# Value projections behind the second query head, high weight parts on ScalarE, and another order of steps in layer 1's attention

### Which function is being tuned?

```python
def _L1_attn_ref(hidden_states, wq, wk, wv, wo):
    q = (hidden_states @ wq.T).reshape(bsz, q_len, H, HD).transpose(0, 2, 1, 3)
    k = (hidden_states @ wk.T).reshape(bsz, q_len, KV, HD).transpose(0, 2, 1, 3)
    v = (hidden_states @ wv.T).reshape(bsz, q_len, KV, HD).transpose(0, 2, 1, 3)
    q = q * cos + _rotate_half(q) * sin
    k = k * cos + _rotate_half(k) * sin
    scores = jnp.einsum('bhqd,bhkd->bhqk', q, jnp.repeat(k, GROUPS, axis=1)) / math.sqrt(HD)
    scores = scores * scale + causal      # scale by key and query position
    probs = jax.nn.softmax(scores, axis=-1)
    attn = jnp.einsum('bhqk,bhkd->bhqd', probs, jnp.repeat(v, GROUPS, axis=1))
    return attn.transpose(0, 2, 1, 3).reshape(bsz, q_len, H * HD) @ wo.T

x = x + _L1_attn_ref(xn, ...) + _L1_ffn_ref(xn, ...)
```

### What does the change do?

Three things: (1) The projections of a group go in the order keys, first two query heads, values, last two query heads (`SEQUENCE`), and the weight chunks are loaded in that order; the low part of the values becomes a step of its own, `vlow`. (2) The high part of each weight chunk is copied by ScalarE, and GpSimd only subtracts. (3) `ORDER` is another one, SyncE's lag falls from 7 to 3, and three tiles are cleared by GpSimd in place of VectorE.

```diff
--- before.py
+++ after.py
@@ -1119,15 +1119,15 @@
 
 
 ORDER = """
-av0 wo0 qk8 low4 low5 qk9 low6 av1 low7 av2 wo1 av3 qk10 qk11 qk12 av4 av5 low8 av6 wo2 wo3 av7 low9 low10 qk13 low11
-qk14 qk15 av8 qk16 av9 qk17 low12 low13 low14 av10 out0 av11 av12 av13 low15 low16 out1 qk18 av14 av15 w0 low17 av16
-qk19 av17 qk20 av18 qk21 low18 low19 av19 w1 qk22 out2 av20 low20 qk23 av21 low21 out3 qk24 low22 av22 qk25 av23 qk26
-av24 low23 av25 qk27 av26 qk28 av27 w2 qk29 av28 qk30 low24 qk31 low25 low26 av29 proj0 low27 proj1 w3 out4 out5 av30
-low28 low29 av31 av32 av33 av34 proj2 low30 low31 proj3 proj4 proj5 av35 av36 av37 av38 av39 w4 proj6 proj7 qknext0 w5
-proj8 vturn0 proj9 qknext1 qknext2 proj10 proj11 lownext0 qknext3 lownext1 qknext4 out6 lownext2 lownext3 out7 qknext5
-qknext6 qknext7
+av0 av1 qk8 wo0 low4 low5 low6 wo1 av2 qk9 qk10 qk11 low7 av3 av4 wo2 low8 av5 low9 qk12 qk13 low10 low11 wo3 av6 av7
+qk14 qk15 low12 qk16 av8 av9 qk17 w0 low13 low14 av10 low15 av11 low16 out0 qk18 av12 out1 low17 av13 av14 qk19 av15 w1
+av16 qk20 av17 qk21 av18 av19 out2 low18 av20 qk22 low19 av21 qk23 low20 av22 low21 qk24 low22 qk25 out3 qk26 qk27
+low23 qk28 w2 av23 av24 av25 low24 low25 low26 av26 av27 qk29 qk30 qk31 av28 low27 av29 proj0 proj1 low28 low29 low30
+out4 out5 w3 low31 av30 av31 av32 proj4 av33 proj5 av34 av35 av36 proj6 av37 av38 w4 av39 w5 proj7 proj2 proj3 qknext0
+proj8 vlow0 proj9 qknext1 qknext2 out6 vturn0 proj10 proj11 lownext0 qknext3 lownext1 qknext4 out7 lownext2 qknext5
+qknext6 qknext7 lownext3
 """
-ACT_LAG, DVE_LAG, POOL_LAG, SP_LAG = 2, 2, 2, 7
+ACT_LAG, DVE_LAG, POOL_LAG, SP_LAG = 2, 2, 2, 3
 
 
 def steps_of(order):
@@ -1138,7 +1138,7 @@
 
 
 STEPS = list(steps_of(ORDER))
-AHEAD_KINDS = ("w", "proj", "vturn", "qknext", "lownext")
+AHEAD_KINDS = ("w", "proj", "vlow", "vturn", "qknext", "lownext")
 
 
 def group_steps(more):
@@ -1149,7 +1149,21 @@
 def first_steps():
 
     first_chunks = [("w", c) for c in range(W_RING)]
-    return first_chunks + [s for s in STEPS if s[0] in AHEAD_KINDS and s not in first_chunks]
+    steps = []
+    for s in STEPS:
+        if s[0] in AHEAD_KINDS and s not in first_chunks:
+            steps.append(s)
+            if s[0] == "proj" and s[1] >= 4 and s[1] % NB:
+                steps += [("pause", 0)] * (max(ACT_LAG, DVE_LAG) - 1)
+    return first_chunks + steps
+
+
+SEQUENCE = (0, 2, 3, 1, 4, 5)
+
+
+def nth(f):
+
+    return NB * SEQUENCE.index(f // NB) + f % NB
 
 
 def bank_user(s):
@@ -1361,7 +1375,7 @@
             def load(c, g, k):
 
                 r = k % RAW_RING
-                src = a["w1"][g, c] if c < NCHUNK else a["wo1"][g, c - NCHUNK]
+                src = a["w1"][g, SEQUENCE[c]] if c < NCHUNK else a["wo1"][g, c - NCHUNK]
                 sp.dma_start(raw[:, r, :], src).then_inc(raw_in[r], 16)
 
             for c in range(RAW_RING):
@@ -1476,6 +1490,7 @@
                 if isinstance(g, int) and f == 0:
                     pe.wait_ge(norm.low_ready, ST // NB)
                 ring_free("proj", f, g)
+                c = SEQUENCE.index(c)
                 if b == 0:
                     pe.wait_ge(w_split, g * CHUNKS + (c + 1))
                 for d in range(DT):
@@ -1546,6 +1561,15 @@
         @block.scalar
         def _(act):
             norm.scalar_sqrt(nc, act, False)
+
+            def high_weights(i, gg):
+
+                act.wait_ge(raw_in[i % RAW_RING], gg * (8 * CHUNKS) + 16 * (i // RAW_RING + 1))
+                act.wait_ge(proj_filled, gg * NFILL + max(0, NB * (i - W_RING + 1)))
+                nc.scalar.activation(wh[:, i % W_RING, :], raw[:, i % RAW_RING, :], ACT.Copy).then_inc(w_high, 1)
+
+            for c in range(RAW_RING):
+                high_weights(c, 0)
             norm.scalar_high(nc, act)
 
             def swap(f, gg):
@@ -1590,6 +1614,14 @@
                         nc.scalar.activation(oth[:, ab, 2 * p:2 * p + 2, :], ring_bank("av", j)[:, 0:2 * P].rearrange("p (h q) -> p h q", h=2),
                                              ACT.Copy, scale=vback[:, 1:2].bitcast(F32)).then_inc(o_high, 1)
 
+                elif kind == "w" and not (isinstance(g, int) and i < RAW_RING):
+                    high_weights(i, g + 1)
+                elif kind == "wo":
+                    k = NCHUNK + i
+                    act.wait_ge(raw_in[k % RAW_RING], g * (8 * CHUNKS) + 16 * (k // RAW_RING + 1))
+                    act.wait_ge(y_added, g * NTOK + 1)
+                    nc.scalar.activation(woh[:, i, :], raw[:, k % RAW_RING, :], ACT.Copy).then_inc(w_high, 1)
+
             def late_step(s, g):
                 kind, n = s
                 if kind in ("qk", "qknext"):
@@ -1612,9 +1644,6 @@
             dve.sem_inc(y_added, 1)
             dve.sem_inc(o_low, 1)
             dve.sem_inc(av_unit, 1)
-            nc.vector.memset(k0h[:].bitcast(F32), 0.0).then_inc(cleared, 1)
-            nc.vector.memset(k0l[:].bitcast(F32), 0.0).then_inc(cleared, 1)
-            nc.vector.memset(keep["araw"][:, 2 * DT + FT - 1, :], 0.0).then_inc(cleared, 1)
             norm.vector(nc, dve, None)
             dve.wait_ge(norm.xn_ready, ST)
             dve.wait_ge(const_in, 64)
@@ -1624,7 +1653,7 @@
                 gg = g + 1
                 r = f if f < 2 else f - 2
                 c = HD1 ** -0.5 if f >= 4 else 1.0
-                dve.wait_ge(proj_filled, gg * NFILL + (f + 1))
+                dve.wait_ge(proj_filled, gg * NFILL + (nth(f) + 1))
                 if r >= 2 or not isinstance(gg, int):
                     dve.wait_ge(kq_ready, gg * 10 + (r - 1))
                 cols = slice(f % NB * BLK, (f % NB + 1) * BLK)
@@ -1640,7 +1669,7 @@
 
             def largest(b, gg):
 
-                dve.wait_ge(proj_filled, gg * NFILL + (3 + b))
+                dve.wait_ge(proj_filled, gg * NFILL + (nth(2 + b) + 1))
                 nc.vector.tensor_reduce(vmax[:, b:b + 1], proj_bank(2 + b), AX.X, ALU.max, apply_absolute_value=True).then_inc(v_step, 1)
 
             def power_of_two(gg):
@@ -1666,10 +1695,10 @@
             def step(s, g):
                 kind, i = s
                 if kind == "proj" and i not in (2, 3):
-                    if i == 4:
-                        low_v(0, g + 1)
-                        low_v(1, g + 1)
                     rope(i, g)
+                elif kind == "vlow":
+                    low_v(0, g + 1)
+                    low_v(1, g + 1)
                 elif kind == "proj":
                     gg = g + 1
                     largest(i - 2, gg)
@@ -1730,9 +1759,8 @@
 
             def split(src, high, low, n):
 
+                pool.wait_ge(w_high, n)
                 pool.sem_inc(waited, 1)
-                nc.gpsimd.tensor_scalar(high, src, 1.0, 1.0, ALU.mult, ALU.mult).then_inc(w_high, 1)
-                pool.wait_ge(w_high, n)
                 nc.gpsimd.tensor_tensor(low, src, high.bitcast(F32), ALU.subtract).then_inc(w_split, 1)
 
             def half(f, gg):
@@ -1771,17 +1799,9 @@
                 kind, i = s
                 gg = g + 1
                 if kind == "w":
-                    pool.wait_ge(raw_in[i % RAW_RING], gg * (8 * CHUNKS) + 16 * (i // RAW_RING + 1))
-
-                    if i >= W_RING:
-                        pool.wait_ge(proj_filled, gg * NFILL + NB * (i - W_RING + 1))
-                    else:
-                        pool.wait_ge(proj_filled, gg * NFILL)
                     split(raw[:, i % RAW_RING, :], wh[:, i % W_RING, :], wl[:, i % W_RING, :], gg * CHUNKS + (i + 1))
                 elif kind == "wo":
                     k = NCHUNK + i
-                    pool.wait_ge(raw_in[k % RAW_RING], g * (8 * CHUNKS) + 16 * (k // RAW_RING + 1))
-                    pool.wait_ge(y_added, g * NTOK + 1)
                     split(raw[:, k % RAW_RING, :], woh[:, i, :], wol[:, i, :], g * CHUNKS + (k + 1))
                 elif kind == "proj" and i not in (2, 3):
                     half(i, gg)
@@ -1802,6 +1822,9 @@
                 pool.wait_ge(kq_ready, KV1 * 10)
                 nc.gpsimd.memset(keep["rot"][0:RROWS, 0:2 * BEGIN], 0.0).then_inc(cleared, 1)
 
+            nc.gpsimd.memset(k0h[:].bitcast(F32), 0.0).then_inc(cleared, 1)
+            nc.gpsimd.memset(k0l[:].bitcast(F32), 0.0).then_inc(cleared, 1)
+            nc.gpsimd.memset(keep["araw"][:, 2 * DT + FT - 1, :], 0.0).then_inc(cleared, 1)
             pool.wait_ge(cleared, 3)
             walk(pool, step, POOL_LAG, late_step, clear_low_rank)
 
```

### What does the profiler show before the change?

One profiled execution on the slowest core, in us unless ns is written; L12 is line 12 of the kernel. 1 busy time (PEld: TensorE's weight loads), 2 busy tenths in 40 slices (PEclk: granted clock), 3 DMA queues, 4 the chain that ended last, 5 costly groups with the idle time before them and its releaser, 6 DMA issues. The chain is left out here.

```text
span 1671.3 us, 29693 instructions
## 1 busy us (share of the span) xinstructions
PE 1486.8 (89%) x9743; PEld 1100.1 (66%) x9743; DVE 1134.8 (68%) x1867; ACT 690.2 (41%) x1387; POOL 950.1 (57%) x808
## 2 busy tenths in 40 slices
PE   5788999999767997997998988988988988789999
PEld 4443444447556876876876866866867866578887
DVE  6887788604548759769759768768768778553233
ACT  4434556681243443443343353344343443232221
POOL 4087999800266666666666666666576575153341
PEclk9999999999898999999999999999999999989999
DMA  6440000000226626526527527527527527522101
GB/s 132 58 75 2 2 2 3 2 2 13 62 42 131 119 57 133 118 51 137 120 44 142 117 47 149 109 52 146 104 53 149 99 53 142 116 61 63 38 15 51
DMA packets 356000, 125.87 MB, mean 75 GB/s; under 512 B 331757, under 2 KB 338125, under 8 KB 355901
## 3 DMA queue, kind: packets, MB, share of 16 engines
q1 hardware_dynamic: 355922, 124.83, 36.7%
HBM read 37.56 MB, written 2.10 MB: 24 GB/s over the span
## 5 line engine op out<-in xcount | busy, mean ns | idle before, releaser
L1796 POOL TENSOR_SCALAR ph<-pexp,rinv 128x1024 f16<-128x1024 f32 (+7 forms) x256 | 230.7, 913 | 204.6 <-DVE rinv L1723 204.6
L1603 ACT ACTIVATE pexp<-ps,negm 128x768 f32<-128x768 f32 (+3 forms) x224 | 177.7, 794 | 244.2 <-DVE negm L1686 242.1
L1697 DVE SCALAR_TENSOR_TENSOR pexp<-pexp,rinv,ph 128x1024 f16<-128x1024 f32 (+7 forms) x256 | 253.6, 998 | 11.9 <-POOL ph L1796 6.1
L72 PE MATMUL ps<-xth,wh 128*128 128x512 f32 (+1 forms) x552 | 222.2, 402 | 5.1 <-POOL wl L2175 2.1
L72 PE MATMUL ps<-kth,qth 128*128 128x512 f32 (+2 forms) x352 | 144.1, 409 | 91.0 <-POOL qtl L1767 50.8
L74 PE MATMUL ps<-xth,wl 128*128 128x512 f32 (+1 forms) x552 | 217.7, 394 | 0.0
L73 PE MATMUL ps<-xtl,wh 128*128 128x512 f32 (+1 forms) x552 | 217.4, 394 | 0.0
L1686 DVE TENSOR_REDUCE negm<-ps 128x1 f32<-128x768 f32 (+3 forms) x224 | 181.7, 817 | 37.1 <-PE ps L1504 36.7
L72 PE MATMUL ps<-pth,vh 128*128 128x256 f16 x576 | 158.1, 275 | 11.8 <-DMA ptl<-pexp 11.8
L1746 POOL TENSOR_TENSOR rot<-rot,raw 128x512 f32<-128x512 f32 x80 | 113.9, 1429 | 92.8 <-ACT rot L1560 80.9
L719 ACT ACTIVATE pt<-ps 128x512 f32<-128x512 f32 x226 | 131.3, 597 | 72.8 <-PE ps L510 46.6
(11 more groups left out here) (228 smaller groups left out, 3349.1 us busy)
## 6 DMA issues: line engine op xcount, KB each, us to landing
raw<-in_w SPq DMA_DIRECT2D x48, 256.0 KB, 2.8
raw<-in_wo SPq DMA_DIRECT2D x32, 256.0 KB, 2.7
qstack<-qpart SPq DMA_DIRECT2D x40, 128.0 KB, 5.3
raw<-in_gate_main SPq DMA_DIRECT2D x10, 256.0 KB, 2.6
raw<-in_up_main SPq DMA_DIRECT2D x10, 256.0 KB, 2.8
raw<-in_down_main SPq DMA_DIRECT2D x10, 256.0 KB, 2.6
resid<-in_x SPq DMA_DIRECT2D x4, 512.0 KB, 5.2
pth<-ph SPq DMA_TRANSPOSE x128, 3.5
```

The lines of the kernel that those rows point to most:

```text
L72: pe.matmul(out, lh, rh, start=first, stop=False)
L1603: nc.scalar.activation(of_head(pexp, n), src, ACT.Exp, bias=negm[:, n:n + 1], accum_out=rowsum[:, n:n + 1]).then_inc(exp_ready, 1)
L1697: nc.vector.scalar_tensor_tensor(out=low_of_head(i), in0=of_head(pexp, i), scalar=rinv[:, i:i + 1], in1=of_head(ph, i), op0=ALU.mult, op1= ...
L1796: nc.gpsimd.tensor_scalar(of_head(ph, m), of_head(pexp, m), rinv[:, m:m + 1], 1.0, ALU.mult, ALU.mult).then_inc(ph_ready, 1)
```

### How long did it take before?

| what | before |
|---|---|
| median of 3 runs | 1674.4 us (1673.59 to 1675.1) |
| the profiled execution | 1673.05 us, span 1671.3 us |
| TensorE busy | 1486.8 us, 89% |
| VectorE busy | 1134.8 us, 68% |
| GpSimd busy | 950.1 us, 57% |
| ScalarE busy | 690.2 us, 41% |
| one stretch of the loop, 680 to 800 us: TensorE, VectorE, GpSimd, ScalarE busy | 108.14, 90.86, 77.21, 51.33 us of 120 |

### Faster or slower?

Run time went down by 1.7%.

The changed kernel takes 1646.44 us (median of four runs, 1643.14 to 1651.08) where the kernel before took 1674.75 us beside it. The ratio is 0.9834, with a 95% interval of 0.9808 to 0.9860: 28.3 us, or 1.7%, faster. The forecast was 1649 us.

What follows compares the result with a forecast made beforehand. TensorE's idle time in layer 1's eight-group attention loop, about 88 us, bounded any gain. Gains of 20 us (query wait), 3 us (exponentials) and 2 us (start) gave 1674.4 - 25 = 1649.4, rounded to 1649 us, range 1620 to 1674.

Steps and rivals of the forecast that it cites:

- The wait of the second head's scores on its low query part: First query wait of each group in layer 1's attention loop, 2.49 us; claimed to go, 8 x 2.5 = 20 us.
- VectorE's chain: Values' maxima and scale, which VectorE runs before finishing the sum for proj7; estimated 6 us against 7.4 us of matmuls.
- 5.5 us of matmuls: Two value projections, 12 matmuls each about 0.23 us apart, put between proj7 and qknext1 as filler against the 2.49 us wait.
- The wait of the fourth head's scores: Second query wait of each group, 2.63 us; claimed to keep its place, counted as zero gain.
- Three us from the waits on exponentials: TensorE's waits for ScalarE's exponentials in the eight-group loop, four or five a group; 3 us counted as gained.
- Two us for the start: Start of layer 1, where VectorE no longer clears three tiles; 2 us counted as gained.
- the risk: Ten ScalarE copies a group delay exponentials, query wait stays: 22 us lost, 1696 us; slower by over 0.2% given 0.13.

### Why was the prediction right in its sum, and wrong in its parts?

The time, 1646.4 us, lies 2.6 us from the forecast of 1649 us. The main cause of the gain is a pair: the value projections behind the second query head, and a new order of the steps in the middle of each group, which keeps the transposes of the probabilities covered without those projections. With the value move alone in the old order the kernel took 1671.42 us against 1671.13 us, no change; with only the middle of the changed kernel put back in its old order it took 1687.64 us, a ratio of 1.0083 in place of 0.9834, 0.0249 or about 42 us worse. With the first steps put back instead, it took 1642.19 us, no loss; with both put back 1667.81 us (0.9969), so that beside the old first steps the middle is worth 0.0158, about 26 us. Without the copies the changed kernel took 1652.67 us against 1673.11 us: 20.4 us of the gain do not need them. What the new middle would bring without the value move was not measured by itself.

**The wait of the second head's scores on its low query part goes, 8 x 2.5 = 20 us: right as a wait, wrong as time.** It went: query waits fell from 50.8 to 30.5 us, 20.3 us, and the part is ready 1.85 us early; the prediction, with 6 us for VectorE's chain against 7.4 us of matmuls behind `proj3`, had left 1.4 us. But the step "that wait should go: 20 us" is the one that failed. Moved alone in the old order, the projections took away 17.6 us of query waits in the stretch from 515 to 1425 us and gave back 10.0 us on exponentials and 10.6 us on transposes. The prediction counted 5.5 us of matmuls where they arrive and not where they are taken from: they had stood between `av34` and `av35`, and without them `av38` waited 1.28 us for its transposes. The changed kernel makes all low parts `low28` to `low31` before `av30`, puts two output projections among them, and sets the query projections singly between the `av` steps; there no such wait is left.

**The wait of the fourth head's scores keeps its size, counted as zero: nearly.** It grew from 2.63 to 3.09 us, about 4 us in eight groups. It is 3.1 us in all seven kernels with the new last steps, which take the output projection `out6` from in front of it, and 2.6 us in the three with the old ones.

**Three us from the waits on exponentials: mis-sized, and with the wrong name.** They fell by 30.4 us, while the waits on transposes, which the sum left out, rose by 19.2 us; net 11.2 us. Part of that is an exchange that brings nothing: with the first steps back in their old order, exponentials are at 30.0 us and transposes at 9.8 us, in place of 5.4 and 31.0 us, and the kernel is as fast. One chain (maximum, exponential, probabilities, transposes) follows the last scores of a group, and the order of the first steps says at which link TensorE meets it, though not always at the same price: with `qk12` alone put ahead of `av5`, transposes fell by 22.6 us and exponentials rose by 26.6 us, and the kernel took 1661.0 us (0.9947).

**Two us for the start, where VectorE no longer clears three tiles: not shown.** The long query wait at the start of the loop (8.39 us before, 8.20 us after) ends at 503.43 us in place of 505.35 us, but that lead of 1.9 us is what is left of a larger one from layer 0. VectorE's first operation in layer 1, before and changed:

```profile
434.35 0.27 DVE L1615 MEMSET k0h<- 128x256 f32 x1 [3.48 <-PEq L202]
```

```profile
429.97 0.64 DVE L139 BATCH_NORM_AGGREGATE l_mv<-stats 128x2 f32<-128x6 f32 x8 [3.21 <-PEq L202]
```

The three clears end at 434.92 us, so they last 0.6 us together. In the kernel with `qk12` put ahead of `av5`, which is the same up to the loop, this operation starts at 436.57 us. So the change does not make this lead of 4.4 us, and what the clearing is worth stays open.

**The copies on ScalarE: taken for the risk, 22 us to lose; they gained.** With the copies alone the kernel took 1655.49 us against 1671.13 us, 0.9901 (0.9863 to 0.9939). The waits on exponentials did not grow, they fell from 39.8 to 29.8 us: ScalarE, busy 41% before, had the room, and a small operation of VectorE on the way to an exponential, which had lasted 1.29 us beside GpSimd's work on the weights, lasted 0.59 us. The 0.61 us counted in the query wait is there as 0.80 us. In the changed kernel the copies count for less: without them it took 1652.67 us, a ratio of 0.9875 (0.9831 to 0.9919), which does not part from 0.9834 (0.9808 to 0.9860).

So the sum came out by luck, because misses had opposite signs: the value move without the new order would have brought nothing of its 20 us, and the order, of which nothing was counted but 3 us, made it pay. With the old order put back ahead of the last steps, and the copies left in, the kernel took 1667.81 us (0.9969), slower than with the copies alone (0.9901).

What stays open: with the values put back ahead of all query heads the changed kernel took 1708.24 us, but the query projections had to move for it, so that the price of the move alone in the new order is not known. Which single step of the middle does most was not tried. SyncE's lag (3 in place of 7) and the clearing on GpSimd were never undone by themselves; they are not enough to cover the transposes, since the kernel with the old middle has both and waits 59.0 us on transposes from 515 to 1425 us, but whether the lag is needed is not known.

### What carries over to other kernels?

When work is moved as filler from one wait to another, price both places: look up what the filler covered where it stood, and what stands ready there without it. Before a wait is counted as time, ask which wait comes next on the same chain; add up all waits of a stretch, over all names, and compare the sums, for a single name may fall by 30 us and rise elsewhere. Where several parts change together, do one alone and undo one alone: here the same value move was worth nothing in one order of steps, and in the other the kernel lost when it was put back.

### What did the runs show of the hardware?

**Behind waits of 2.5 to 3.3 us TensorE can run at the lower of its two clocks.** In the changed kernel, behind the wait of 3.09 us that ends at 741.87 us, matmuls of the same shape start 0.43 us apart (timeline of TensorE, changed kernel):

```profile
743.10 0.63 PE L72 MATMUL ps<-kth,qth 128*128 128x512 f32 x1
743.53 0.63 PE L73 MATMUL ps<-ktl,qth 128*128 128x512 f32 x1
743.96 0.63 PE L74 MATMUL ps<-kth,qtl 128*128 128x512 f32 x1
```

and in a kernel that differs only in the order of a group's first steps, put back as before (1642.19 us), behind a wait of 3.08 us in the same place, 0.23 us apart:

```profile
744.16 0.39 PE L73 MATMUL ps<-ktl,qth 128*128 128x512 f32 x1
744.39 0.40 PE L74 MATMUL ps<-kth,qtl 128*128 128x512 f32 x1
```

The two levels are 1.2 and 2.4 GHz. The Trainium skill, page "TensorE: Matmul & The Clock Gate", Part 1, "Wait — 56ns, not 53.3ns?", gives 426.7 ns and 215.7 ns from start to start for 512 columns at the two levels. The trace's 0.43 us agrees with that, and its 0.23 us is a little longer. Busy times and granted clock by stretch (the columns are the stretch, its length, the busy times of TensorE, its weight loads, VectorE, ScalarE and GpSimd with their instructions, then the granted clock, the DMA share and GB/s), changed kernel and then the one with the first steps back:

```profile
740.00:760.00 20.00, 14.13 (x76) 10.99 (x76) 17.18 (x32) 9.35 (x24) 13.91 (x14) 0.81 0.60 120
```

```profile
742.00:762.00 20.00, 14.92 (x103) 12.22 (x103) 18.25 (x34) 10.06 (x26) 14.04 (x14) 1.00 0.60 121
```

The granted clock is 0.81 in the one and 1.00 in the other; from 742.2 to 745.3 us it is 0.50 in the changed kernel. In the kernel before it is 0.50 too, from 737.0 to 739.4 us, behind the wait of 2.49 us that ends at 734.63 us. Over the span it is 0.966 in the changed kernel and 0.973 in the one with the first steps back, and TensorE is busy 1485.3 and 1479.6 us with the same matmuls. So the kernel whose matmuls wait longer in all (64.8 us against 60.5 us, from 515 to 1425 us) was not the slower one. In that stretch its longest wait on exponentials or transposes is 2.8 us, and the changed kernel's is 4.4 us; that the length of the waits decides this, through the clock, was not tested by itself. A kernel with the middle steps of a group put back as before pays more: 1497.8 us busy at 0.961, 12.5 us of the 42.6 us by which its span is the longer. The same wait did not lower the clock in every group (in the kernel with the first steps back the starts behind the wait that ends at 623.02 us are 0.43 us apart as well), and what decides that was not tried.

**A VectorE operation on two numbers a partition can last as long as the GpSimd operation beside it:** 1.29 us in place of 0.17 us, ending within 0.03 us of it. In the kernel before, VectorE's scaling of the reciprocals of two row sums (line 1723) ran from 776.67 to 777.96 us, and GpSimd's subtraction for the output weights (line 1736) from 776.66 to 777.93 us. The Trainium skill, page "SBUF — State Buffer", section "Who interferes with whom", says that VectorE shares one pair of its ports with GpSimd, and that where VectorE runs in a mode that takes both of its pairs, which `tensor_scalar` can, the one who comes second is held for the whole instruction of the other. These two spans agree with it; in which mode VectorE ran, no run here shows.
